# A graph network's edge loop: first filter layer as three 32-row products in three banks, lower sums as one product

### Which function is being tuned?

```python
h = jnp.maximum(_layernorm(x, axis=-1), 0.0)
xs = x[:, :C] @ (W_in2f_s / np.sqrt(C))                        # C = 128; x is h here
xv = jnp.einsum('nci,cf->nfi', x[:, C:].reshape(n, C, 3), W_in2f_v) / np.sqrt(C)
sj, vj = xs[idx_j], xv[idx_j]                                  # source node of each edge
Yv = Y1_SCALE * r_ij / norm(r_ij)
s2 = stack([sj * Y0, einsum('efi,ei->ef', vj, Yv) / sqrt(3)])
v2 = stack([sj[:, :, None] * Yv[:, None, :], vj * Y0])
h = shifted_softplus(f_ij @ Wf1 + bf1)                         # 20 attributes to 128
W = (h @ Wf2 + bf2) * rcut_ij[:, None]
m_s = s2 * W[:, :2 * F]
m_v = v2 * W[:, 2 * F:4 * F]
agg = segment_sum(concatenate([m_s, m_v, ...]), idx_i, num_segments=n)
S = shifted_softplus(agg[:, :2 * F] @ W1_s) @ W2_s             # scale factors left out
V = (agg[:, 2 * F:8 * F] @ W1_v) @ W2_v
x = x + concatenate([S, V])
x = x + L1_gnn(relu(layernorm(x)), edge_index)                 # second layer, dense in the epilogue
```

### What was edited?

The first filter layer's operands are cut to the 32 rows of each tile, and its three products go to three banks. The transposition is put into unused columns of the last of these banks, is done before the second tile's sums and not the first's, and so also waits until VectorE has read the layer's result. ScalarE's copy of it moves behind the scaled one-hots of the second tile. The order of the six products in `prod` is changed so that those for the lower sums lie side by side, and four lower products of 128 columns become one of 512.

```diff
--- before.py
+++ after.py
@@ -730,8 +730,9 @@
         zerof = sb("zerof", [P, D], F32)
 
         psW = ps("psW", [P, 2, D])
-        psZ = ps("psZ", [P, D])
-        psF = ps("psF", [P, D])
+        psZ3 = ps("psZ", [P, GT, D])
+        psZ = psZ3[:, :, 0:P]
+        psF = psZ3[:, GT - 1, P:2 * P]
         psA = ps("psA", [P, D])
         psN = ps("psN", [P, 2, D])
 
@@ -814,13 +815,13 @@
         @block.scalar
         def _(act):
             def attributes():
-                act.copy(fT[:, :], psF[0:GT * RW, 0:P]).then_inc(fT_ready, 1)
+                act.copy(fT[:, :], psF[0:GT * RW, :]).then_inc(fT_ready, 1)
 
             def soften(n):
 
                 act.wait_ge(z_ready, n + 1)
                 act.wait_ge(h_added, n + 1)
-                act.activation(absz[:, :], psZ[:, 0:GT * P], ACT.Abs).then_inc(abs_done, 1)
+                act.activation(absz[:, :].rearrange("p (j n) -> p j n", j=GT), psZ, ACT.Abs).then_inc(abs_done, 1)
                 act.wait_ge(abs_done, n + 1)
                 act.activation(expz[:, :], absz[:, :], ACT.Exp, scale=-1.0).then_inc(exp_done, 1)
                 act.wait_ge(exp_done, n + 1)
@@ -872,11 +873,11 @@
                 if prepare:
                     factors(p, (q + 1) % RING, s + 1, (0,))
                     upper(p, s + 1)
+                    factors(p, (q + 1) % RING, s + 1, (1,))
                     if turn:
                         act.wait_ge(rec_turned, s + 3)
                         act.wait_ge(z_ready, s + 2)
                         attributes()
-                    factors(p, (q + 1) % RING, s + 1, (1,))
                     act.wait_ge(node_in[(q + 1) % RING], landed(i, q + 1))
                     begin_along(p, (q + 1) % RING)
                 flush(t + 2, (u + 2) % 2, (ends >> (u + 2)) & 1)
@@ -924,7 +925,8 @@
                 if not first:
                     dve.wait_ge(hr_ready, n)
                     dve.wait_ge(hu_ready, n)
-                dve.scalar_tensor_tensor(out=hsum[:, :], in0=psZ[:, 0:GT * P], scalar=0.0, in1=logz[:, :],
+                dve.scalar_tensor_tensor(out=hsum[:, :].rearrange("p (j n) -> p j n", j=GT), in0=psZ, scalar=0.0,
+                                         in1=logz[:, :].rearrange("p (j n) -> p j n", j=GT),
                                          op0=ALU.max, op1=ALU.add).then_inc(h_added, 1)
 
             def rest(q, n):
@@ -947,11 +949,11 @@
 
             def products(p, q, j, r):
                 xs = spread(node[:, q, j, 0:C].rearrange("p (o f) -> p o f", o=1), 1, 2)
-                dve.tensor_tensor(prod[:, r, 0:2, :], psW[:, r, 0:2 * C].rearrange("p (k f) -> p k f", k=2), xs, ALU.mult)
-                dve.tensor_tensor(prod[:, r, 2, :], psW[:, r, 2 * C:3 * C], along[:, p, j, :], ALU.mult)
+                dve.tensor_tensor(prod[:, r, 0:5:4, :], psW[:, r, 0:2 * C].rearrange("p (k f) -> p k f", k=2), xs, ALU.mult)
+                dve.tensor_tensor(prod[:, r, 5, :], psW[:, r, 2 * C:3 * C], along[:, p, j, :], ALU.mult)
                 xv = node[:, q, j, C:D].rearrange("p (i f) -> p i f", i=3)
                 wd = spread(psW[:, r, 3 * C:4 * C].rearrange("p (o f) -> p o f", o=1), 1, 3)
-                dve.tensor_tensor(prod[:, r, 3:6, :], wd, xv, ALU.mult).then_inc(prod_done, 1)
+                dve.tensor_tensor(prod[:, r, 1:4, :], wd, xv, ALU.mult).then_inc(prod_done, 1)
 
             def empty(t, r):
 
@@ -1023,12 +1025,13 @@
         @block.tensor
         def _(pe):
             def turn(q):
-                pe.transpose(psF[0:GT * RW, 0:P], rec[:, q, :, :].rearrange("p j w -> p (j w)"),
+                pe.transpose(psF[0:GT * RW, :], rec[:, q, :, :].rearrange("p j w -> p (j w)"),
                              ident[:, :]).then_inc(rec_turned, 1)
 
             def z():
                 for j in range(GT):
-                    last = pe.matmul(psZ[:, P * j:P * (j + 1)], wf1[:, j, :], fT[:, :], start=True, stop=True)
+                    rows = slice(RW * j, RW * j + RW)
+                    last = pe.matmul(psZ[:, j, :], wf1[rows, j, :], fT[rows, :], start=True, stop=True)
                 last.then_inc(z_ready, 1)
 
             def filter_(p, j, r):
@@ -1049,17 +1052,10 @@
                 return pe.matmul(dst, left, right, start=False, stop=False, skip_group_check=True)
 
             def sums(p, j, r):
-                def low(n, right):
-                    add(psA[0:SW, C * n:C * (n + 1)], shot[:, p, j, 0, :], right)
-
-                def high(n, left, right):
-                    add(psA[SW:P, C * n:C * (n + 1)], left, right)
-
-                low(0, prod[:, r, 0, :])
-                high(0, hot[:, p, j, :], prod[:, r, 2, :])
+                add(psA[0:SW, :], shot[:, p, j, 0, :], prod[:, r, 0:4, :].rearrange("p k f -> p (k f)"))
+                add(psA[SW:P, 0:C], hot[:, p, j, :], prod[:, r, 5, :])
                 for i in range(3):
-                    low(1 + i, prod[:, r, 3 + i, :])
-                    high(1 + i, shot[:, p, j, 1 + i, :], prod[:, r, 1, :])
+                    add(psA[SW:P, C * (1 + i):C * (2 + i)], shot[:, p, j, 1 + i, :], prod[:, r, 4, :])
 
             def counts(p, q, j):
                 dhot = node[:, q, j, D:ROW].bitcast(BF16)
@@ -1078,15 +1074,14 @@
                     pe.wait_ge(prod_done, t + 1)
                     if ahead:
                         filter_(p if j < GT - 1 else 1 - p, (j + 1) % GT, (u + 1) % 2)
-                    if j == 0 and prepare and turned:
+                    if j == 0:
+                        pe.wait_ge(keys_ready, s + 1)
+                        pe.wait_ge(shot_ready, s + 1)
+                    if j == 1 and prepare and turned:
                         pe.wait_ge(rec_in[(q + 2) % RING], landed(i, q + 2))
                         pe.wait_ge(fT_ready, s + 2)
+                        pe.wait_ge(h_added, s + 3)
                         turn((q + 2) % RING)
-                        pe.wait_ge(keys_ready, s + 1)
-                        pe.wait_ge(shot_ready, s + 1)
-                    elif j == 0:
-                        pe.wait_ge(keys_ready, s + 1)
-                        pe.wait_ge(shot_ready, s + 1)
                     if j == GT - 1 and prepare and turned:
                         pe.wait_ge(fT_ready, s + 3)
                         z()
@@ -1105,6 +1100,7 @@
             pe.wait_ge(fT_ready, 1)
             z()
             pe.wait_ge(rec_in[1], 16 * GT)
+            pe.wait_ge(h_added, 2)
             turn(1)
             pe.wait_ge(hu_ready, 1)
             pe.wait_ge(hr_ready, 1)
```

### What does the profiler show before the change?

The page is one execution under the profiler, slowest core; times in us unless marked ns, Lnnn a source line. Parts: engine busy times, 40 slices in busy tenths (PEclk is TensorE's granted clock), DMA queues, the critical chain, the costliest instruction groups (busy, mean ns, idle before and its releaser), DMA issues. The chain is left out here.

```text
span 741.1 us, 19652 instructions
## 1 busy us (share of the span) xinstructions
PE 659.0 (89%) x5602; PEld 499.2 (67%) x5602; DVE 587.9 (79%) x1680; ACT 500.9 (68%) x1427; POOL 435.7 (59%) x485
## 2 busy tenths in 40 slices
PE   0487747999999999999999999999999998889898
PEld 0476626777777777777777777777777777875543
DVE  9999727888889889888888888888988883857113
ACT  0699627878877887788788778788878864352240
POOL 4194467777777777677777777777777726600000
PEclk9999968999999999999999999999999999999999
DMA  6553026556446545645555555555456876762003
GB/s 213 185 192 140 24 79 178 183 153 198 150 146 189 167 145 166 189 147 154 165 180 151 166 169 160 165 165 170 146 176 173 144 82 177 140 123 56 0 0 139
DMA packets 34604, 108.25 MB, mean 146 GB/s; under 512 B 7933, under 2 KB 14448, under 8 KB 34328
## 3 DMA queue, kind: packets, MB, share of 16 engines
q0 software_dynamic: 21024, 82.40, 38.5%
q1 hardware_dynamic: 12882, 25.10, 12.0%
q10 hardware_dynamic: 672, 0.43, 0.2%
HBM read 91.81 MB, written 9.54 MB: 137 GB/s over the span
## 5 line engine op out<-in xcount | busy, mean ns | idle before, releaser
L775 POOL DMA_INDIRECT loop_rec<-rec_dram,loop_stage x192 | 188.3, 981 | 93.0 <-issue 53.2
L1049 PE MATMUL loop_psA<-loop_prod,loop_shot 128*64 128x128 f32 x2604 | 204.9, 277 | 15.0 <-ACT loop_psA L854 7.3
L837 ACT ACTIVATE loop_shot<-loop_hot,loop_rec 128x64 f32<-128x64 f32 x744 | 197.0, 337 | 26.6 <-DVE loop_hot L913 26.2
L781 POOL DMA_INDIRECT loop_node<-node_dram,loop_rec x186 | 179.7, 966 | 56.7 <-issue 47.6
L1049 PEld LDWEIGHTS loop_psA<-loop_prod,loop_shot 128*64 128x64 f32 x2604 | 160.3, 137 | 67.1 <-issue 47.8
L941 DVE SCALAR_TENSOR_TENSOR loop_along<-loop_node,loop_rec,loop_along 128x128 f32<-128x128 f32 x372 | 103.3, 346 | 31.7 <-ACT loop_along L844 31.7
L1035 PE MATMUL loop_psW<-bias,ones 128*128 128x512 f32 x186 | 106.8, 574 | 2.4 <-DVE loop_hr L932 1.9
L954 DVE TENSOR_TENSOR loop_prod<-loop_psW,loop_node 128x384 f32<-128x384 f32 x186 | 101.6, 546 | 0.0
L950 DVE TENSOR_TENSOR loop_prod<-loop_psW,loop_node 128x256 f32<-128x256 f32 x186 | 78.1, 420 | 14.0 <-PE loop_psW L1039 7.2
L1049 PE MATMUL loop_psN<-loop_node,loop_khot 128*128 128x128 bf16 x372 | 83.1, 305 | 0.3
L1049 PE MATMUL loop_psA<-loop_prod,loop_hot 128*64 128x128 f32 x372 | 81.0, 299 | 0.0
(11 more groups left out here) (253 smaller groups left out, 1128.9 us busy)
## 6 DMA issues: line engine op xcount, KB each, us to landing
end_swap<-AT SPq DMA_DIRECT2D x2, 1600.0 KB, 16.3
AT<-end_swap SPq DMA_DIRECT2D x2, 1600.0 KB, 16.0
loop_rec<-rec_dram,loop_stage POOLq DMA_INDIRECT x192, 2.7
loop_node<-node_dram,loop_rec POOLq DMA_INDIRECT x186
rec_dram<-sort_REC SPq DMA_DIRECT2D x1, 2656.2 KB
node_dram<-sort_X SPq DMA_DIRECT2D x10, 256.0 KB, 3.0
sort_X<-in_x_dram SPq DMA_DIRECT2D x1, 2304.0 KB
end_X<-in_x_dram SPq DMA_DIRECT2D x1, 2304.0 KB
```

Source lines behind the costliest of these rows:

```text
L775: pool.indirect_dma_start(out=rec[:, q, j, :], out_offset=None, in_=rec_dram, in_offset=bass.IndirectOffsetOnAxis(ap=stage[:, q, j:j + 1], ...
L781: pool.indirect_dma_start(out=node[:, q, j, :], out_offset=None, in_=node_dram, in_offset=bass.IndirectOffsetOnAxis(ap=rec[:, q, j, DST:DS ...
L837: last = act.activation(shot[:, p, j, c, :], hot[:, p, j, :], ACT.Copy, scale=rec[:, q, j, CO + c:CO + c + 1])
L1049: return pe.matmul(dst, left, right, start=False, stop=False, skip_group_check=True)
```

### How long did it take before?

| | before |
|---|---|
| median of three runs | 743.08 us (742.67 to 744.29) |
| the profiled execution | 742.98 us, span 741.1 us |
| edge loop on TensorE | 115.2 to about 614.5 us of the span |
| TensorE busy (PE) | 659.0 us, 89% |
| VectorE busy (DVE) | 587.9 us, 79% |
| ScalarE busy (ACT) | 500.9 us, 68% |
| GpSimd busy (POOL) | 435.7 us, 59% |
| mean granted TensorE clock | 0.982 |

### What was expected?

TensorE, busy 454.62 of 467.5 us, was taken to bound the steady edge loop until VectorE or the chain through ScalarE takes over. 743 - 22 (filter layer) + 6 (waits, flushed tiles) = 727 us, range 717 to 739.

### What happened to the run time?

Faster: a run takes 0.58% less time than it did.

The changed kernel takes 740.11 us (738.84 to 741.37, seven runs), the kernel before on the same chip 744.12 us (742.67 to 744.76). The ratio is 0.9942, 95% interval 0.9929 to 0.9954: 4.0 us faster, where 727 us, 16 less than 743, were forecast.

A forecast was written before the change was run, and what follows sets the result against it.

The forecast's parts named there:

- a shorter stream on TensorE shortens the loop, less about 6 us for waits and flushes: Steady edge loop: TensorE busy 454.62 of 467.5 us, so a shorter stream shortens it; about 6 us given back.
- the first filter layer saves 0.36 us in each group: First filter layer: three products side by side in 0.25 us plus 0.15, not 0.76; saving 0.36 in 62 groups, 22 us.
- the lower sums as one product of 512 columns cost nothing and gain nothing: Sums: the low product of 512 columns streams the same columns with four high products beside it; saving taken as zero.
- the slow outcome of 816 us: Sums: high products wait for the low one's first pass, 0.51 us later, 95 us over 186 tiles; slower: chance 0.10.
- the transposition's new place costs only part of a small allowance: Transposition: keeps its cost but also waits for the hidden sum; about 6 us given back for waits and flushed tiles.

### Why was the prediction wrong?

The direction was right and the size was not: 4.0 us faster, not 16. The edge loop runs in 62 groups of three tiles, and VectorE makes one hidden sum in each, so the distance between two of them is a group's length. The measured outcome has one main cause. TensorE by itself got 0.24 us quicker in each group, which is 15 us, but in most groups VectorE, in a ring with ScalarE, sets the pace. The 19 groups with a flush (a block's sums are copied out and cleared) take 9.17 us on average before and after, the groups that catch up behind them 7.27 and 7.25 us, and those at the end of a pass of the hardware loop 7.83 and 7.81 us. Only 17 of the 59 groups of the steady loop got notably shorter, by 2.6 us in all. With three of VectorE's additions left out of each group in both kernels, the same change was worth 12.9 us (735.74 to 722.84); with all flushes left out of both, 11.3 us (728.14 to 716.89).

**That a shorter stream on TensorE shortens the loop, less about 6 us for waits and flushes.** This step failed. It was read from the average share of VectorE, 88% in the steady loop. That average mixes groups in which VectorE has slack with groups in which it has none. The kernel before showed it already: in a group with a flush VectorE went from one hidden sum to the next in 9.11 us with no wait for TensorE, and it was TensorE that waited, 0.44 us for ScalarE's clear of the sums. The prediction took 22 us saved and gave back 6; of the 15 us by which TensorE really became quicker, 11 were lost. In the 59 groups these are some 4.6 us in those with a flush, 2.9 behind one, 2.2 at the end of a pass of the hardware loop, which the prediction did not name, and 1.5 in the rest, where they are the price of the transposition's new place (last step below).

**That the first filter layer saves 0.36 us in each group.** The mechanism was right, the size was off. The three products do run side by side: their six passes go in two waves, and from the first to the sums are 0.42 us, before 0.76. The prediction put 0.40 us for all of it: two passes at 0.127 us, which is 0.76 divided by six, and 0.15 us for the change of array shape. But six passes before started 0.11 us apart, and 0.20 us of the 0.76 passed between the last one and the sums; those 0.2 us are the same after the change. New are 0.09 us in front (the layer starts 0.32 us behind the filter's last product instead of 0.23) and 0.10 us between the two waves, which start 0.21 us apart and not 0.11. Together that is 0.51 us, and a plain group, one without flush or end of pass, went from 7.76 to 7.52 us on TensorE: 0.24 us, 15 us in 62 groups, not 22. Why the second wave comes so late is not shown. The Trainium skill, in TensorEngine Tiling (Array Packing), section Tiling Modes, says that a change of tiling mode, not just of the tile, drains TensorE; the trace agrees in that the layer starts 0.09 us later at the change from 128 to 32 rows.

**That the lower sums as one product of 512 columns cost nothing and gain nothing.** This held: 1.03 us for the sums before and after. Four high products run beside the one low product, though they stand behind it in the program: in the changed kernel the low product's first pass starts at 412.65 us, high ones at 412.66 and 412.93, and the low one's second pass only at 413.13. The Trainium skill, in TensorE: Matmul & The Clock Gate, section The mechanism, says that matmuls start strictly in program order. The trace of the kernel before differs too: a product for another part of the array started at 654.37, ahead of the second pass of an earlier one at 654.87. So the measurement decides, and the slow outcome of 816 us that the prediction feared, high products held up behind the long low one, did not come.

**That the transposition's new place costs only part of a small allowance.** This held roughly. Moved by itself in the kernel before, it made the kernel 0.47% slower (0.25 to 0.69%), by 2.4 us in the steady loop. Put back into its old place in the changed kernel, it made the steady loop 1.5 us shorter, and the ratio to the kernel before stayed 0.994. All of the 1.5 us lie in groups without a flush, not behind one and not at the end of a pass (7.50 to 7.41 us on average in 17 of them); in the others VectorE's ring hides it.

### What carries over to other kernels?

Where the work of a loop differs from one step to the next, measure each engine's step length by kind of step, from one instruction that comes once per step to the next, and count the saving only in the steps where the changed engine is the last to be ready. A step whose length is made up of another engine's work without a wait for the changed one gives nothing. The average busy share, 88% here, did not tell that VectorE had no slack in a third of the groups and little in another third. Counted by kind, 17 groups at 0.24 us give an estimate of 4.1 us for the loop, of which the trace shows 3.1.

### What did the runs show of the hardware that was not expected?

- Three float32 products of 32 rows in three banks, side by side, cost 0.51 us of TensorE's time between full-shape products and the sums (0.42, and 0.09 more in front), where the same three one after another at 96 rows cost 0.76: a third less, not two thirds. About 0.2 us from the last pass to the sums stayed as it was, and 0.19 us are new: 0.09 in front, 0.10 between the two waves.
- The end of a pass of the hardware loop comes with a stop of VectorE of 0.37 us or a little more. In the kernels without flushes, while TensorE was slower, this cost nothing; once TensorE had gained 0.24 us a group, every fourth group took 7.8 us instead of 7.52 (14 waits, 3.2 us in all).
